# Two FFN-style layers on one core: another order for the first loads, x in halves, and the first layer's weights multiplied from the other side

### Which function is being tuned?

```
w = scale * weight * y                     # per batch b, 256 x 256
w = w * rsqrt(sum(w * w, axis=2) + 1e-8)   # each row to unit length
E = x.reshape(b, 256, 1024)                # a plain reshape, not a transpose
c = einsum('boi,bil->bol', w, E).reshape(b, 1024, 256)
x = x + tanh(c @ W @ A1 @ A2 + bias)       # first layer
x = x + ffn(attention(cond, x))            # second layer: fp32 attention, int8-style quantized FFN
```

### What was edited?

It does four things, all before or during the first products.

1. The loads of x for batch 0 are cut into halves of 512 columns (256 KB each, four of them) and all issued by SP; the ACT queue keeps only y. The order on SP becomes: wl, the first halves of both row blocks, W, A1, A2, the second halves, and then as before.
2. M is made from the other side: PE transposes W alone, multiplies A1 and W-transposed to (W A1) transposed (`wa1T`, written where A1 lay), and multiplies that with A2. The transposes of A1 and their copy go.
3. PE's order changes. x_T(0) moves in front of everything but the warm-up transposes (34 in place of 30); 8 more transposes of the identity (`WARM1`) follow those of W; the first of the two weight products stands before the transposes of w, the second between mix(0) and mix(1).
4. Work goes to other engines or places: ACT scales w of batch 1 (DVE keeps batch 0) and copies W-transposed out of PSUM; DVE makes one half block of xl in place of a whole one, POOL the other half blocks, after all ten of its small loads; on ACT and DVE the split of M moves ahead of that of mix(1), and ACT rounds x of batch 1 after it. w of both batches is transposed into banks 6 and 7 in place of 4 and 5.

The diff, cut to its core:

```diff
-    ROWS_FIRST = 4
-    WARM0 = 30
+    WARM0 = 34
+    WARM1 = 8
...
-            sp.dma_start(xn[:, 0, 0, :], x_rows(0, 0)).then_inc(ld_x[0][0], 16)
+            for c in range(DC):
+                sp.dma_start(xn[:, 0, c, half(0)], x_rows(0, c)[:, half(0)]).then_inc(ld_x0[0][c], 16)
+            sp.dma_start(wf[:], square(l0_w)).then_inc(ld_wf, 16)
             sp.dma_start(a1[:], square(l0_a1)).then_inc(ld_a1, 16)
-            sp.dma_start(wf[:], square(l0_w)).then_inc(ld_wf, 16)
             sp.dma_start(a2[:], square(l0_a2)).then_inc(ld_a2, 16)
+            for c in range(DC):
+                sp.dma_start(xn[:, 0, c, half(1)], x_rows(0, c)[:, half(1)]).then_inc(ld_x0[1][c], 16)
...
-            act.dma_start(xn[:, 0, 1, :], x_rows(0, 1)).then_inc(ld_x[0][1], 16)
...
             row_norms()
-            x_hi(0, 0)
-            x_hi(0, 1)
-            act.wait_ge(foldT_ps, 1)
-            copy(a1T, blocks(6), a1T_ready)
+            act.wait_ge(wfT_ps, 1)
+            copy(wfT, blocks(7), wfT_ready)
+            x0_hi(0)
+            act.wait_ge(dn_ready, 1)
+            for c in range(DC):
+                act.activation(wmix[:, 1, c, :], wmix[:, 1, c, :], ACT.Copy, scale=col("dn", DC + c)).then_inc(w_act, 1)
             mixT_hi(0)
             mixT_hi(1)
-            act.wait_ge(a12_ps, 1)
-            copy(a12[:], blocks(2), a12_ready)
-            x_hi(1, 0)
+            act.wait_ge(wa1T_ps, 1)
+            copy(wa1T[:], blocks(2), wa1T_ready)
+            x0_hi(1)
             mixed_hi(0)
-            x_hi(1, 1)
+            act.wait_ge(m_ps, 1)
+            copy(mh[:], blocks(3), mh_ready)
             act.activation(col("junk"), ones[:, 0:1], ACT.Tanh)
             mixed_hi(1)
-            act.wait_ge(m_ps, 1)
-            copy(mh[:], blocks(3), mh_ready)
+            for c in range(DC):
+                x1_hi(c)
...
+            x_T(0)
+            pe.wait_ge(ld_wf, 16)
+            square_T(7, wf).then_inc(wfT_ps, 1)
+            for _ in range(WARM1):
+                pe.transpose(ps[:, 0, 0:P], ident[:], ident[:])
             pe.wait_ge(ld_a1, 16)
-            square_T(6, a1).then_inc(foldT_ps, 1)
...
+            pe.wait_ge(wfT_ready, 1)
+            square_mm(2, a1, wfT).then_inc(wa1T_ps, 1)
...
             mix(0)
-            x_T(0)
-            pe.wait_ge(a12_ready, 1)
-            pe.wait_ge(wfT_ready, 1)
+            pe.wait_ge(wa1T_ready, 1)
+            pe.wait_ge(ld_a2, 16)
+            square_mm(3, wa1T, a2).then_inc(m_ps, 1)
             mix(1)
             pe.wait_ge(ld_rows, 16 * 7)
             pe.transpose(ps[:, 6, 0:16], rows[:], ident[0:16, 0:16]).then_inc(rowsT_ps, 1)
-            square_mm(3, wfT, a12).then_inc(m_ps, 1)
             pe.wait_ge(ld_qk, 32)
             pe.wait_ge(cols_ready, 1)
+            pe.wait_ge(wTl_ready, B)
```

More of the change, by code:

```diff
@@ L188, in build_block @@
             wk1s = sb("wk1s", [P, DC, D], F32, scope)
-        a1T, wfT = x1T[:, NH - 1, :, 0:D], x1T[:, NH - 1, :, D:2 * D]
-        a12 = a1
+        wfT = x1T[:, NH - 1, :, D:2 * D]
+        wa1T = a1
         wqT, wkT = wf, wl
@@ L263, in build_block @@
         ld_rows, ld_scal, ld_y, ld_mix = sem("ld_rows"), sem("ld_scal"), sem("ld_y"), sem("ld_mix")
-        ld_x = [[sem(f"ld_x{b}{c}") for c in range(DC)] for b in range(B)]
+        ld_x0 = [[sem(f"ld_x0{h}{c}") for c in range(DC)] for h in range(2)]
+        ld_x1 = [sem(f"ld_x1{c}") for c in range(DC)]
         ld_a1, ld_a2, ld_wf = sem("ld_a1"), sem("ld_a2"), sem("ld_wf")
@@ L392, in row_norms, with x0_hi, x1_hi @@
                 act.activation(col("rt", 0, 4), col("s2", 0, 4), ACT.Sqrt).then_inc(rt_ready, 1)
-            def x_hi(b, c):
-                act.wait_ge(ld_x[b][c], 16)
-                copy(xh[:, b, c, :], xn[:, b, c, :], xh_ready)
+            def x0_hi(h):
+                for c in range(DC):
+                    act.wait_ge(ld_x0[h][c], 16)
+                    copy(xh[:, 0, c, half(h)], xn[:, 0, c, half(h)], xh_ready)
+            def x1_hi(c):
+                act.wait_ge(ld_x1[c], 16)
+                copy(xh[:, 1, c, :], xn[:, 1, c, :], xh_ready)
             def mixT_hi(b):
                 act.wait_ge(wT_ps, b + 1)
-                copy(wTh[:, b], ps[:, 4 + b, :], wTh_ready)
+                copy(wTh[:, b], ps[:, 6 + b, :], wTh_ready)
             def mixed_hi(n):
@@ L618, in _ @@
                                    ALU.add))
[L619 to L622, removed]
+            dve.tensor_tensor(col("dn", 0, 4), col("r0", 0, 4), col("t0", 0, 4), ALU.mult).then_inc(dn_ready, 1)
+            dve.wait_ge(dn_ready, 1)
+            for c in range(DC):
+                w = wmix[:, 0, c, :]
+                dve.tensor_scalar(w, w, col("dn", c), None, ALU.mult).then_inc(w_dve, 1)
             dve.wait_ge(xh_ready, 2)
-            low(xl[:, 0, 1, :], xn[:, 0, 1, :], xh[:, 0, 1, :], xl_ready)
+            low(xl[:, 0, 1, half(0)], xn[:, 0, 1, half(0)], xh[:, 0, 1, half(0)], xl_dve)
             for b in range(B):
                 dve.wait_ge(wTh_ready, b + 1)
[L627 to L630, removed]
+                low(flat(wTl[:, b]), ps[:, 6 + b, :], flat(wTh[:, b]), wTl_ready)
             def mixed_lo(n):
@@ L645, in _ @@
             mixed_lo(0)
+            dve.wait_ge(mh_ready, 1)
+            low(flat(ml[:]), ps[:, 3, :], flat(mh[:]), ml_ready)
             mixed_lo(1)
@@ L918, in _, with x_lo @@
                         ((C_BIAS, l0_bias), (C_BQ1, bq1), (C_BK1, bk1), (C_BQ2, bq2), (C_BK2, bk2), (C_BV, bv))]
[L920 to L927, removed]
+            def x_lo(b, c, s, part):
+                pool.wait_ge(xh_ready, part)
+                pool.tensor_tensor(xl[:, b, c, s], xn[:, b, c, s], xh[:, b, c, s].bitcast(F32),
+                                   ALU.subtract).then_inc(xl_pool, 1)
+            for at_row, v in vectors:
                 pool.dma_start(rows[at_row:at_row + v.shape[0], :], v).then_inc(ld_rows, 16)
@@ L944, in x1_lo @@
                                        x1h[:, n // 2, c, half(n)].bitcast(F32), ALU.subtract).then_inc(x1l_ready, 1)
+            x_lo(0, 0, half(0), 1)
             for c in range(DC):
-                x_lo(1, c, xl1_ready)
+                x_lo(0, c, half(1), DC + c + 1)
+            for c in range(DC):
+                x_lo(1, c, slice(0, L), 2 * DC + c + 1)
             for n in range(NH):
@@ L1029, in x_T @@
                     if n == 0:
-                        pe.wait_ge(wTl_ready, c + 1)
+                        for o in range(DC):
+                            pe.wait_ge(ld_x0[0][o], 16)
                     else:
```

34 lines of the change are left out of this document (15 added, 19 removed).

### Where does the old version spend its time?

How to read it: one execution, slowest core, us unless ns; L and a number is a source line. 1 busy time by engine, 2 the same in 40 slices (tenths; PEclk the granted TensorE clock), 3 DMA queues, 4 the chain that set the end, 5 groups by cost and what they waited for, 6 DMA issues and landing times.

```text
span 241.4 us, 3860 instructions
## 1 busy us (share of the span) xinstructions
PE 227.7 (94%) x1447; PEld 185.2 (77%) x1447; DVE 152.8 (63%) x328; ACT 120.9 (50%) x218; POOL 69.5 (29%) x95
## 2 busy tenths in 40 slices
PE   7379899999999999999999999999999999998994
PEld 7169799988997999989999998889999644433342
DVE  0772434687475568756876566455556497999963
ACT  2517442675334434443444534555436669944932
POOL 5265240433000000380572500000000065673750
PEclk9959999999999999999999999999999999999998
DMA  5980006600000000000000000000000000000044
GB/s 149 380 298 3 0 0 181 204 1 0 3 0 0 3 0 0 3 1 1 3 0 0 3 0 0 3 1 0 3 0 1 3 0 0 3 0 0 0 170 177
DMA packets 6817, 9.61 MB, mean 40 GB/s; under 512 B 768, under 2 KB 4880, under 8 KB 6800
## 3 DMA queue, kind: packets, MB, share of 16 engines
q1 hardware_dynamic: 6192, 8.59, 10.5%
q10 hardware_dynamic: 288, 0.79, 0.9%
q0 software_dynamic: 320, 0.01, 0.1%
HBM read 7.28 MB, written 2.10 MB: 39 GB/s over the span
## 4 chain that ended last, share of the span: by engine, by line
PE 77%; DVE 13%; issue 3%; DMA 3%; ACT 2%; POOL 1%; DVEq 0%; POOLq 0%
PE ps L1007 53%; PE ps L1151 6%; DVE hmax L851 4%; PE ps L1334 3%; PE ps L991 3%; DMA wl<-in_L_cond_weight 3%; PE ps L1286 2%; DVE hid L846 2%; PE ps L1036 1%; PE ps L1191 1%; PE ps L1360 1%; PE ps L999 1%; DVE wmix L622 1%; POOL hid L970 1%; DVE hi L893 1%
## 5 line engine op out<-in xcount | busy, mean ns | idle before, releaser
L1007 PE MATMUL ps<-vh,pth 128*128 128x256 f32 x128 | 37.4, 292 | 0.3 <-DVE ptl L594 0.3
L1007 PE MATMUL ps<-vl,pth 128*128 128x256 f32 x128 | 36.1, 282 | 0.0
L1007 PE MATMUL ps<-vh,ptl 128*128 128x256 f32 x128 | 36.1, 282 | 0.0
L469 ACT ACTIVATE prob<-ps,small 128x1024 f32<-128x1024 f32 x16 | 17.8, 1115 | 21.7 <-DVE small L741 21.7
L484 ACT ACTIVATE outT<-ps,small 128x128 f32<-128x128 f32 x32 | 10.0, 366 | 33.3 <-PE ps L1191 33.3
L1007 PE MATMUL ps<-x1h,xh 128*128 128x512 f32 x64 | 26.2, 409 | 0.0
L739 DVE TENSOR_REDUCE small<-ps 128x1 f32<-128x1024 f32 x16 | 19.6, 1222 | 10.1 <-PE ps L1007 9.9
L1007 PE MATMUL ps<-x1h,xl 128*128 128x512 f32 x64 | 25.2, 393 | 0.0
L1007 PEld LDWEIGHTS ps<-vh,pth 128*128 128x128 f32 x128 | 24.4, 191 | 0.9 <-issue 0.9
L1007 PE MATMUL ps<-x1l,xh 128*128 128x512 f32 x64 | 25.0, 390 | 0.0
L1007 PEld LDWEIGHTS ps<-vl,pth 128*128 128x128 f32 x128 | 24.5, 191 | 0.0
(11 more groups left out here) (224 smaller groups left out, 549.9 us busy)
## 6 DMA issues: line engine op xcount, KB each, us to landing
result<-yst SPq DMA_DIRECT2D x8, 256.0 KB, 2.1
xn<-in_x SPq DMA_DIRECT2D x3, 512.0 KB, 8.8
wdn<-in_L_ffn_w_down SPq DMA_DIRECT2D x1, 704.0 KB, 7.4
wgn<-in_L_ffn_w_gate SPq DMA_DIRECT2D x1, 640.0 KB, 4.4
wun<-in_L_ffn_w_up SPq DMA_DIRECT2D x1, 640.0 KB, 5.3
xn<-in_x ACTq DMA_DIRECT2D x1, 512.0 KB, 8.4
a<-in_L_ffn_aux_weight SPq DMA_DIRECT2D x2, 256.0 KB, 8.6
wvf<-in_L_cond_Wv SPq DMA_DIRECT2D x1, 512.0 KB, 9.4
```

What stands on the lines that cost most here:

```text
L469: act.activation(prob[:, j % 2, :], ps[:, 2 * (j % 2):2 * (j % 2) + 2, :], ACT.Exp, bias=col("nb", j % 2), scale=ATT_SCALE, accum_out=col( ...
L1007: last = pe.matmul(dst, a, b, start=(n == 0), stop=(n == len(passes) - 1))
```

### How long did it take before?

| | us |
|---|---|
| median of 3 runs | 244.15 (243.93 to 244.63) |
| the profiled execution's own time | 243.51 |
| its span | 241.4 |
| PE busy in the span | 227.7 (94%) |
| DVE, ACT, POOL busy | 152.8, 120.9, 69.5 |
| mean granted clock of TensorE | 0.983 of full speed |

### What did the forecast say?

PE, busy for 94% of the span, was taken to bound the kernel. -3.7 us up to mix(0) and -0.4 us from there to project(0) sum to -4.1 us, giving 240.1 us against the median of 244.15; range 238.9 to 242.6.

### What happened to the run time?

Faster: a run takes 1.6% less time than it did.

The changed kernel took 240.41 us in the median of 4 executions (239.06 to 242.43), against 244.39 for the kernel before beside it: a ratio of 0.9844, with a 95% interval of 0.9809 to 0.9879. The forecast was 240.1. So 4.0 us were gained where 4.1 were forecast. But the four executions lie 3.4 us apart, where those four of the kernel before lay within 0.9, and their mean granted clocks differ with them: 242.43 at 0.984, 240.73 and 240.09 at 0.991, 239.06 at 0.996. Comparisons by ratio leave out executions with an unusually low clock; since the clock is the point here, the experiments list all executions.

What follows compares the result with a forecast made beforehand.

Steps and rivals of the forecast that it cites:

- Up to mix(0): From the kernel's start to mix(0) on PE: mix(0) at 14.4 in place of 18.11, -3.7 us.
- when the first data come: Loads at the start: at 384 GB/s, first halves of x land at 8.24, W at 8.84, A1 at 9.52.
- warm-up, to 7.02, hidden by the wait for x: PE's start: 34 transposes in place of 30 take 5.50 us and end before x lands, no cost.
- no hold by POOL: DVE's scaling of w of batch 0, ahead of mix(0): no cost taken from POOL, bounds 0 and 0.8 us.
- rival A: First loads: the halves of x come slowly, at 181 GB/s, everything 1.5 us later, 241.6 us; chance 0.07.
- rival B: Around mix(0): the clock still falls at 11.2 and returns at 18.0, 2.4 us lost, 242.5 us; chance 0.09.
- From mix(0) to project(0): PE between these two: 10.14 us in place of 10.55, -0.4 us.
- nearly all given back in that pause: Behind mix(1): work and waits leaving PE's row are nearly offset by a new pause, 1.44 us plus 0.14.
- Behind project(0): The rest of the kernel: both programs alike, POOL's blocks for mix(2) with 4 us of slack.
- the gain travels to the end, since PE sets the time from there on: After project(0): the gain, -4.1 us in sum, reaches the kernel's end.
- rival D: Past an early mix(0): a wait, as at mix(2) for POOL's blocks, takes the gain back, 244 us; chance 0.05.
- Rival C: From the pause before x_T(0) into mix(0): low clock loses 6.2 us against 4.1 gained, 246.2 us; chance 0.05.

Runs made afterwards that it cites:

- experiment 11: The kernel before with x's second row block of batch 0 issued by SP in place of ACT: median 244.47 us, ratio 1.0017.
- experiment 12: The kernel before with x of batch 0 in four 256 KB loads on SP and 64 columns wide small products: median 243.13 us, ratio 0.9935.
- experiment 1: The changed kernel again, with no edit: median 240.65 us, ratio 0.9841.
- experiment 2: The changed kernel with its small products (one or two columns) put between parts of mix(2): median 242.18 us.
- experiment 3: The changed kernel with the small vectors' transpose ahead of mix(1) and DVE's copy of them ahead of its low parts: median 240.43 us, ratio 0.985.
- experiment 5: The changed kernel without 28 of its 32 instructions of small products: 235.11 to 235.94 us, ratio 0.9638.
- experiment 6: The changed kernel with the second half of the small products moved behind mix(2): median 241.41 us, ratio 0.9868.
- experiment 9: The changed kernel with its small products 64 columns wide in place of one or two: 238.19 to 238.68 us, ratio 0.9781.
- experiment 7: The kernel before with POOL's first subtraction waiting until DVE has scaled all four blocks of w: median 242.49 us, ratio 0.9936.
- experiment 8: The kernel before with 70 warm-up transposes in place of 30: median 242.75 us, ratio 0.995.
- experiment 10: The changed kernel with the edits of experiment 3 and experiment 9 and 26 warm-up transposes in place of 34: median 237.12 us, ratio 0.9727.

### Why was the prediction right, and where it was not?

**Up to mix(0): right in sum (14.4 forecast, 14.22 measured), by luck: two errors cancelled.** The step "when the first data come" was mis-sized: x was forecast for 8.24 and came at about 7.1; W for 8.84, and came 5.8 us after its issue at 2.20, at 8.0. It kept wl and y where they were and took off only the amount of x; the pieces brought wl in 0.9 us sooner as well (5.1 us to landing in place of 6.0), which experiments 11 and 12 show. The step "warm-up, to 7.02, hidden by the wait for x" failed the other way. It took the mean of 30 transposes, 0.16 us each; but they are slow at first, and how long differs: the 34 ended at 8.32 here, and at 7.91, 7.61, 7.27, 7.73, 7.21 and 6.85 in experiments 1, 2, 3, 5, 6 and 9. So the warm-up was the bound in this profile and x was not; in that of experiment 9 it was x.

The rest of that stretch held: the first product 1.87 (1.94 forecast), the clock at 1.00 from 8 us to 31, the transposes, ACT's copy and DVE's low part 0.60 and 0.70, the scalings 350 ns, no hold by POOL. ACT was ahead of the transposed w (it waited 0.75 us there). That is not because W came sooner, for its transposes ended at 9.63 as forecast (9.56); ACT's copy, two roundings and two scalings took 2.4 us from there, where 3.0 had been allowed. Rivals A and B did not come about. Experiments 7 and 8 priced the two things that made the head dear before: POOL's hold (2.1 us on DVE) and the low clock (2.15 us on PE: 1.97 + 3.09 - 1.18 - 1.73). What folding the weights from the other side, the order on PE and the pieces of x gave each by itself in the changed kernel, no run parts.

**From mix(0) to project(0): right.** 10.34 by the chain against 10.14 forecast, with the pause behind mix(1) at 1.38 (1.58 forecast). Experiment 3 shows that the pause was worth 1.4 us, as the step "nearly all given back in that pause" says.

**Behind project(0): wrong.** The step "the gain travels to the end, since PE sets the time from there on" failed in most executions. The search there was for waits, and there were none; POOL had its slack. What came was the clock, at a stretch that was priced at nothing because nothing in it was moved. It is rival D's outcome in part (a loss further on), by a mechanism D did not name: 3.1 us lost in the profiled execution, less in others, nothing in some. Without a fall the change is worth more than was forecast: experiment 1's undisturbed profile has a span of 237.0 against 241.4. That the median came out at 4.0, so near the 4.1, is luck in part: the three executions at a mean clock of 0.996 or 0.997 took 238.92 to 239.06, some 5 us less than the median of the kernel before, and the other seven gave part of that back.

Rival C had a clock that costs more than the change gains. The clock did fall, but behind the place that C named, so it never reached that price. B's doubt, that one profile can't settle the clock, was the right one at the wrong place: the fall came in one execution of the same kernel at 31.3 and in another not at all. The Trainium skill says in "TensorE: Matmul & The Clock Gate", Part 1, that the gate keeps a step of its own, which doesn't start with the kernel. These two executions agree with that, and do not prove it.

In pieces of 256 KB the first loads ran no slower (181, 214, 317 and 371 GB/s in the four stretches from 2 to 6 us, where the kernel before had 134, 163, 181 and 388), and what lay ahead of them came in 0.8 us sooner (experiments 11 and 12). The Trainium skill's rule, "DMA: Bandwidth & Descriptors", section "Bandwidth", to gather loads to 1 MiB or more, would have had it the other way. The traces speak against it for these loads; the page's figures are for loads issued by GpSimd, and these were issued by SP.

### What carries over to other kernels?

When a change moves PE's work, look also at what it does not move: in this kernel a stretch in which PE was busy all the time with products of one or two columns cost a fall of the clock in some executions and not in others. Read the granted clock by stretches and list all executions with their clocks, since a median over them can hide that a gain was made in one place and lost in another. The stretch could be mended in place, here by streaming 64 columns per weight load at the same 3.5 us; other widths were not tried.

### What did the runs show of the hardware that was not expected?

- PE's clock fell from 1.00 to 0.50 while PE was 100% busy by the profile, during or right after 3.5 us of products of one or two columns. With 64 columns in the same instructions neither profile of experiments 9 and 10 shows a fall there, and the mean clock of all ten executions was 0.996 to 1.000.
- Of a subtraction of two SBUF tensors on DVE and one on POOL, the one that started second was held up: 1.36 us for DVE's half block behind POOL, where a whole block took 1.21 with POOL on no such work; 3.26 for POOL's behind DVE, where it took 2.35 as the first.
- The granted clock reads 1.00 in the first microseconds, but the first 34 transposes took 6.79 us there, 0.20 each, where eight take 0.87 later, 0.11 each. At half the pace this looks like the lower clock, which the column then doesn't show; that is inferred, no run settles it.
